# A vision-transformer tower on one core: packed 192-feature contraction, and cross-partition copies queued behind the stack transfers

## The chip, the cores and the metric

The kernel runs on one core of a Trainium2 chip. The metric is the device time of one execution in microseconds (us). Lower is better. The kernel before takes 2082.4 us (median of two runs, 2080.97 and 2083.84).

## The reference, cut to what matters

64 images of 224x224x3 become 14x14 = 196 tokens of 192 features each, then pass one attention layer and one routed-attention layer, both causal, both with a residual.

```
h = patches(images) @ W + b                      # 64 x 196 x 192, five shifted copies folded in
z = layernorm(h)
q, k, v = split(z @ w_attn + b_attn)             # 12 heads of 16
s = (q * 16**-0.5) . (k + rel)                   # causal, softmax over keys
h = h + (softmax(s) @ v) @ w_proj + b_proj
z = layernorm(h)
gate = top-2 weights from relu(z @ Wg1 + bg1) @ Wg2 + bg2      # 3 experts
q, k = z @ Wqk + bqk ; v_e = z @ Wv[e] + bv[e]   # 3 heads of 64; q_0 passes a 3-tap convolution
h = h + concat_e(w_e * softmax(q_e . k_e / 8) @ v_e) @ Wp + bp
```

All of it is float32. For the scores of the first attention the kernel splits each f32 number into three bf16 parts (high, middle, low) and stacks them over 96 partitions, so that one bf16 matmul carries six products of parts.

## The kernel before, in words

There are two phases. The **token phase** (the first 213 us) makes the tokens and stores them in DRAM. It is untouched but for the constants loaded at its end. The **main phase** is a software pipeline over images, written out by hand. In each step every engine runs a fixed list of pieces, each for another image, in stages one step apart: NEXT (load and first layer norm), A (q, k, v), B (first pass of scores, for the row maxima), C (second pass of scores with keys on partitions, exponentials, values, and, before, the output projection), DE (second layer norm, projections and gate of the second layer) and F (its attention and the last projection). A turn is four steps. Two turns are written out, 13 run in a loop, and the last turn with four drain steps is written out again. Engines are in order, so a wait holds back all that is queued behind it on that engine. The order of the lists is at the end of each engine's block (`for st in steps(pe)` and the like).

The pieces that the prediction speaks of:
- `a1`/`d1`/`y2`/`f3` turn normalized rows into feature-major form (four PE transposes each), ACT copies them out (L865).
- `a2` projects q, k and v (L615 `natural`, L623 `widths`), `d2` projects q, k, v and gate of the second layer, `cp` and `f4` are the two output projections (L615). The 192 features are two halves of 96, the bias is a 97th row.
- After `a2`: ACT takes the high part of q, DVE makes the rests and k + rel (L1077, L1083, L1090), ACT the middle parts (L865), POOL the low parts (L591, L594). SP then fills `qstack` and `kstack` with six DMAs each (L535, L539). The next step's `b_group` 0 waits for all of them.
- `b_group` (L629 masks, L633) and DVE's `max_b` (L1030, L1033); `c_group` (L639), ACT's exponentials (L879), POOL's causal zeros (L569), `p_group` (L730) on 32-column tiles of the array.
- `e1`/`f1` are the two passes of scores in the second layer. Each head has 64 features, padded to 128 partitions with zeros in `fkp`.
- DVE splits the row maxima into three parts, PE transposes them (`b4`, `e2`), and SP copies those of the first attention into three more rows of `qstack` (L548).

SP's list in a step is: tokens in (L520), twelve stack copies, result out (L543), maxima row (L548).

Of the kernel before, what the change touches and what calls it, by code (L numbers as in the profile page):

```python
# [5 lines left out]
ALU = mybir.AluOpType  # L6
ACT = mybir.ActivationFunctionType
AX_X = mybir.AxisListType.X
F32 = mybir.dt.float32
# [5 lines left out]
TB = T // 2  # L15
# [37 lines left out]
def variant(rc, cc, chunk):  # L53
# [8 lines left out]
W97 = dict(wq=2 * D, wk=2 * D, wv=2 * D, wproj=2 * D, fqk=2 * 3 * 128, fvg=2 * (D + GATE), wp=2 * D, rel=2 * T)  # L62
W128 = dict(ident=128, maskn=4 * TB, sel=E * TB, tokb=2 * D, conv=4, wg2=E * GATE, bg2=2 * E,
            keep=len(VARIANTS) * 4)


def columns(widths):
    at, out = 0, {}
    for name, w in widths.items():
# [5 lines left out]
C97, N97 = columns(W97)  # L75
# [11 lines left out]
    "X": [("b1", B, "maxn", 2), ("a2", A, "k_sum", 1), ("b2", B, "maxn", 4), ("b3", B, "maxn", 6),  # L87
          ("d2", DE, "conv_ready", 3), ("e1", DE, "fmaxn", 3)],
    "Y": [("f1", F, "fexp", 2), ("c1", C, "cexp", 2), ("c2", C, "cexp", 4), ("c3", C, "cexp", 6),
          ("c4", C, "cexp", 8), ("b4", B, "mT_ready", 1)],  # L90
    "Z": [("e2", F, "fmT_ready", 1), ("p", C, "y_read", 2), ("y1", C, "yn_ready", 1)],
    "W": [("a1", A, "xnT_ready", 1), ("d1", DE, "xn2T_ready", 1), ("f2", F, "comb_ready", 1),
          ("f3", F, "combT_ready", 1), ("f4", F, "res_ready", 1),
          ("y2", C, "ynT_ready", 1), ("cp", C, "h2_ready", 1)],
# [4 lines left out]
    xn_ready=1, xnT_ps=1, xnT_ready=1, q_ps=1, k_ps=1, v_ps=1, q_hi=1, k_sum=1, q_rest=1, k_hi=1, k_rest=1,  # L99
    q_mid=1, k_mid=1, q_lo=1, k_lo=1, v_ready=1,  # L100
    s_ps=3, maxn=6, m_parts=1, mT_ps=1, mT_ready=1,
    st_ps=4, cexp=8, cmasked=8, pv_done=4, y_ps=1, y_read=2, ynat_ps=1, yn_ready=1, ynT_ps=1, ynT_ready=1, proj_ps=1,
    h2_ready=1, xn2_ready=1, xn2T_ps=1, xn2T_ready=1, f_ps=1, fq_ready=1, fk_ready=1,
    conv_ready=3, fv_ready=1, logit_in=1, gmax_in=1, gexp=1, top_in=1, texp=1, w_ready=1, fs_ps=1, fmaxn=3, fm_parts=1, fmT_ps=1,
    fmT_ready=1, fst_ps=1, fexp=2, fmasked=2, comb_ps=1, comb_ready=1, combT_ps=1, combT_ready=1, fin_ps=1, res_ready=1,
    var_ready=1, rstd_ready=1, var2_ready=1, rstd2_ready=1)

OWN = dict(norm=4, norm2=4, max=3, fmax=3, comb=2, conv=3, gate=3, gate2=9, yn=1, top=2)  # L110


# [1266 lines left out]
```

## Time and profile before

| | |
|---|---|
| runs | 2083.84 and 2080.97 us |
| the profiled execution | 2079.17 us, its span 2077.1 us |
| mean granted PE clock | 0.954 |
| busy share of the span | PE 93%, DVE 68%, ACT 37%, POOL 29% |
| chain that ended last | PE 81%, issue 4%, ACT 2%, DVE 1%, SP's queue 1% |
| instructions | 48511 |
| HBM traffic | 53.21 MB read, 19.27 MB written |

PE is busy almost throughout, and the chain of work that ended last lies on it for four fifths of the span. In the 600 us from 400 on DVE is busy for 452 us, ACT for 259 and POOL for 198. SP computes nothing. Its queue time, the time to issue a DMA, stands in the timeline and in the chain as SPq.

### The profile page before, as it was taken

How to read it: one execution, taken by the hardware profiler on the slowest of the kernel's cores; microseconds unless marked ns; L12 is line 12 of the kernel's file. 1: busy time of each engine (PE TensorE's matmuls, PEld its weight loads, DVE VectorE, ACT ScalarE, POOL GpSimd, SP SyncE). 2: the span in 40 equal slices, each digit the busy share in tenths (PEclk: the TensorE clock that was granted, in tenths of full speed). 3: DMA queues.
4: the chain of work that ended last, by engine and by line, in shares of the span. 5: the costliest groups of instructions: out<-in, count | busy, mean ns of one | idle time of the engine just before them, and what ended most of it. 6: DMA issues, size and time to landing. Idle time of an engine off the chain costs nothing.

```text
span 2077.1 us, 48511 instructions
## 1 busy us (share of the span) xinstructions
PE 1924.9 (93%) x16688; PEld 1726.1 (83%) x16688; DVE 1421.9 (68%) x4631; ACT 774.2 (37%) x1921; POOL 594.2 (29%) x1550
## 2 busy tenths in 40 slices
PE   7999389999898989898989989898989899999997
PEld 7999368888787878787878878787878788888876
DVE  7211258888686868686877868686868777788743
ACT  0000134444343444343444434344434344444431
POOL 2000123333232333232333323233323233333320
PEclk9999689999999999999999999999999999999977
DMA  7777111111111111111111111111111111111100
GB/s 279 251 250 243 48 42 45 47 48 48 35 48 49 48 41 48 34 49 49 48 49 41 47 35 48 49 48 40 48 35 49 49 48 49 38 48 48 44 15 9
DMA packets 135650, 134.49 MB, mean 65 GB/s; under 512 B 18961, under 2 KB 130321, under 8 KB 131217
## 3 DMA queue, kind: packets, MB, share of 16 engines
q1 hardware_dynamic: 121266, 121.61, 20.0%
q10 hardware_dynamic: 14144, 9.64, 1.4%
q8 instruction: 155, 2.54, 0.5%
q14 instruction: 85, 0.70, 0.1%
HBM read 53.21 MB, written 19.27 MB: 35 GB/s over the span
## 4 chain that ended last, share of the span: by engine, by line
PE 81%; issue 4%; ACT 2%; DVE 1%; SPq 1%; POOL 0%; DMA 0%; POOLq 0%; DVEq 0%
PE X L623 15%; PE Y L639 11%; PE X L615 10%; PE W L615 9%; PE X L633 8%; PE Z L730 8%; PE X L629 5%; PE W L667 5%; PE W L607 5%; PE Z L740 2%; PE Y L633 2%; ACT ynT L865 1%; PE Z L804 1%; SPq L535 0%; SPq L539 0%
## 5 line engine op out<-in xcount | busy, mean ns | idle before, releaser
L558 POOL TENSOR_TENSOR rstd<-vare,mhalf 98x2 f32<-98x2 f32 x128 | 88.1, 689 | 1034.3 <-DVE vare L1008 1034.3
L879 ACT ACTIVATE probs<-Y 98x490 f32<-98x490 f32 (+1 forms) x512 | 246.6, 535 | 209.8 <-PE Y L639 209.8
L1030 DVE TENSOR_REDUCE mx<-X 98x4 f32<-98x784 f32 x192 | 186.5, 971 | 176.0 <-PE X L633 173.3
L567 POOL TENSOR_TENSOR hold<-mhalf 98x1 f32<-98x1 f32 x640 | 143.1, 224 | 404.7 <-ACT probs L879 354.5
L569 POOL TENSOR_SCALAR_AFFINE_SELECT probs<-probs 98x294 f32<-98x294 f32 x512 | 227.2, 444 | 0.0
L629 PE MATMUL X<-maskn,ident 98*98 98x196 bf16 (+3 forms) x768 | 131.7, 278 | 88.9 <-issue 63.8
L730 PE MATMUL Z<-probs,vaug 98*32 98x196 f32 (+1 forms) x3072 | 186.4, 299 | 3.2 <-POOL probs L569 3.2
L623 PE MATMUL X<-xnT,w 97*96 97x196 f32 (+1 forms) x1024 | 184.9, 333 | 0.0
L623 PEld LDWEIGHTS X<-xnT,w 97*96 97x96 f32 (+1 forms) x1024 | 169.8, 166 | 4.8
L633 PEld LDWEIGHTS X<-kstack,qstack 96*98 96x98 bf16 x1536 | 130.9, 132 | 44.6 <-issue 35.2
L730 PEld LDWEIGHTS Z<-probs,vaug 98*32 98x32 f32 x3072 | 113.6, 111 | 57.8 <-issue 20.4
L639 PE MATMUL Y<-qstack,kstack 99*98 99x196 bf16 (+1 forms) x1536 | 148.6, 233 | 3.1 <-ACT fprobs L871 2.1
L623 PE MATMUL X<-xn2T,w 97*128 97x196 f32 (+1 forms) x768 | 151.0, 347 | 0.0
L319 PE MATMUL Y<-weff,xts 128*128 128x192 f32 x768 | 132.9, 331 | 15.1 <-DVE weff L386 15.1
L319 PEld LDWEIGHTS Y<-weff,xts 128*128 128x128 f32 x768 | 128.3, 194 | 15.1 <-DVE weff L386 15.1
L633 PE MATMUL X<-kstack,qstack 96*98 96x196 bf16 (+1 forms) x1536 | 139.6, 237 | 0.0
L629 PEld LDWEIGHTS X<-maskn,ident 98*98 98x98 bf16 x768 | 69.4, 125 | 84.0 <-issue 70.0
L623 PEld LDWEIGHTS X<-xn2T,w 97*128 97x128 f32 (+1 forms) x768 | 131.2, 196 | 9.6 <-issue 0.6
L639 PEld LDWEIGHTS Y<-qstack,kstack 99*98 99x98 bf16 x1536 | 116.0, 126 | 26.2 <-ACT fprobs L871 2.4
L639 PE MATMUL Y<-fq,fkp 128*98 128x196 f32 (+1 forms) x768 | 123.4, 317 | 0.0
L639 PEld LDWEIGHTS Y<-fq,fkp 128*98 128x98 f32 x768 | 115.6, 188 | 3.1
L667 PE MATMUL W<-vf,fprobs 98*98 98x65 f32 x1152 | 115.6, 257 | 2.6 <-POOL fprobs L569 2.0
(127 smaller groups left out, 3787.4 us busy)
## 6 DMA issues: line engine op xcount, KB each, us to landing
qstack<-qparts SPq DMA_DIRECT2D x384, 73.5 KB, 2.6
kstack<-kparts SPq DMA_DIRECT2D x384, 73.5 KB, 2.6
xts<-xt SPq DMA_DIRECT2D x24, 1152.0 KB, 5.4
ha<-h_tokens SPq DMA_DIRECT2D x64, 147.0 KB
out<-res SPq DMA_DIRECT2D x64, 147.0 KB
h_tokens<-hos ACTq DMA_DIRECT2D x96, 96.0 KB, 3.7
xts<-xe SPq DMA_DIRECT2D x8, 1152.0 KB, 5.6
wraw<-wtok SPq DMA_DIRECT2D x5, 576.0 KB, 6.1
```

Source lines behind the costliest of these rows:

```text
L319: mm = nc.tensor.matmul(to, x[:, c, n], weff[:, variant(rc, cc, c), :], start=(c == 0), stop=(c == CHUNKS - 1))
L567: nc.gpsimd.tensor_tensor(hold[:, n:n + 1], mhalf[:, 0:1], mhalf[:, 1:2], ALU.subtract)
L569: nc.gpsimd.affine_select(out=own_blocks, in_=own_blocks, compare_op=ALU.is_ge, fill=0.0, base=0, pattern=[[0, E], [1, TB]], channel_multi ...
L615: mm = nc.tensor.matmul(to[0:TB, b * width:(b + 1) * width], xT[0:contract(half), half, b * TB:(b + 1) * TB], w[0:contract(half), half, :] ...
L623: mm = nc.tensor.matmul(to, w[0:contract(half), half, at:at + m], xT[0:contract(half), half, :], start=(half == 0), stop=(half == 1))
L629: return nc.tensor.matmul(to, ident16[0:TB, 0:TB], table[:, 0:n], start=start, stop=False, skip_group_check=True)
L633: return nc.tensor.matmul(to, keys_or_queries, others, start=False, stop=True, skip_group_check=True)
L639: mm = nc.tensor.matmul(Y[0:TB, bank, col:col + T - b * TB], keys[:, b * TB:(b + 1) * TB], queries[:, b * TB:T], start=(j, b) in ((0, 0), ...
L667: mm = nc.tensor.matmul(to, fprobs[:, bank, col:col + TB], vf[:, k, kb, e, :], start=(kb == 0), stop=(kb == b))
L730: mm = nc.tensor.matmul(Z[rows, bank, at + b * TB:at + T], vaug[:, k, b, h, :], probs[:, g, pb, col:col + T - b * TB], start=(b == 0), sto ...
L879: nc.scalar.activation(probs[:, g, bank, 0:USED[bank]], Y[0:TB, bank, 0:USED[bank]], ACT.Exp).then_inc(sem["cexp"], 1)
L1030: nc.vector.tensor_reduce(mx[:, 1, 4 * g:4 * g + 4].rearrange("p (a b) -> p a b", a=2), X[0:TB, 0:2, 0:2 * T].rearrange("p a (h j) -> p a ...
```

## The change

The main phase is rebuilt.
- **Contraction.** The 192 features are stored as rows 0 to 127 and rows 64 to 191, so each projection is one 128-row matmul and one 64-row matmul on the lower or upper half of the array. The side matmuls of different halves are issued next to each other. Biases leave the matmul (added to the key table, by ACT's scale and shift, or by POOL to the residual). Transposes write 128 instead of 96 rows.
- **Second attention.** Heads are no longer padded. Two of them sit on partitions 0 to 63 and 64 to 127, and the third has its queries on the lower and its keys on the upper half. Two new DMAs a step (`crossings`) copy half of each to the other half, and `e1` waits for them.
- **q and k together.** One 128 x 588 tile holds both, so there is one pass each for sum, high, rest, middle and low. Eight heads lie on 128 partitions and four on 64, so each of the 12 stack copies becomes two, 24 DMAs a step. SP queues crossings and maxima behind them.
- **Banks and groups.** First-pass scores run in four groups of three heads, `p_group` becomes three rounds of four heads with one matmul each in four column tiles, and the output projection moves from stage C to stage DE.
- **Engines.** Layer norm's last pass goes from DVE to ACT (`Identity` with scale and shift), and the splitting of maxima from DVE to POOL.

```diff
-                    if st.active(A):
-                        k = st.slot(A, QUAD)
-                        wait_ready(sp, st, "st_ps", A, back=QUAD)
-                        wait_ready(sp, st, "q_lo", A)
-                        for b, part in enumerate((0, 0, 0, 1, 1, 2)):
-                            sp.dma_start(qstack[b * HD:(b + 1) * HD, k], qparts[:, st.slot(A, 2), part, :]
-                                         ).then_inc(stack_in[k], 16)
-                        wait_ready(sp, st, "k_lo", A)
...
+                def stacks(st):
+                    k, j = st.slot(A, QUAD), st.slot(A, 2)
+                    wait_ready(sp, st, "st_ps", A, back=QUAD)
+                    wait_ready(sp, st, "qk_lo", A)
+                    for b, (qpart, kpart) in enumerate(zip((0, 0, 0, 1, 1, 2), (0, 1, 2, 0, 1, 0))):
+                        rows = slice(b * HD, (b + 1) * HD)
+                        for stack, part, eight, four in ((qstack, qpart, slice(0, T), slice(0, ED)),
+                                                         (kstack, kpart, slice(T, 2 * T), slice(ED, 128))):
+                            sp.dma_start(stack[rows, k, 0:8], parts[:, j, part, eight]).then_inc(stack_in[k], 16)
+                            sp.dma_start(stack[rows, k, 8:HEADS], parts[four, j, part, 2 * T:3 * T]
+                                         ).then_inc(stack_in[k], 16)
+                def crossings(st):
+                    k = st.slot(DE, 2)
+                    wait_ready(sp, st, "f2_ready", DE)
+                    sp.dma_start(across[LOW, k], fqk2[HIGH, k, FIRST]).then_inc(across_in[k], 16)
+                    sp.dma_start(across[HIGH, k], fqk2[LOW, k, LAST_ROWS]).then_inc(across_in[k], 16)
...
+                    if st.active(A):
+                        stacks(st)
+                    if st.active(DE):
+                        crossings(st)
+                    if st.active(B):
+                        maxima(st)
+                    if st.active(F):
+                        store(st)
...
+                def e1(st):
+                    st.wait_bank(pe, sem, "X", "e1")
+                    k = st.slot(DE, 2)
+                    pe.wait_ge(across_in[k], st.pair(DE) * 32 + 32)
...
+                def project(st, xT, w, wide, width, first_wait, done, done_wide, bias):
...
+                    for c in range(3):
+                        whole_part(to[c], sides[c], weights[c], x, c in (0, 2))
+                    st.wait_bank(pe, sem, "W0", first_wait)
+                    tokens = [W[0:TB, 0, b * width:(b + 1) * width] for b in range(2)]
+                    for b in range(2):
+                        whole_part(tokens[b], HIGH, block_rows(xT, b), wide, b == 0)
...
+                    side_part(to[0], sides[0], weights[0], x)
+                    side_part(to[2], sides[2], weights[2], x).then_inc(sem[done], 1)
+                    side_part(to[1], sides[1], weights[1], x).then_inc(sem[done], 1)
+                    for b in range(2):
+                        side_part(tokens[b], HIGH, block_rows(xT, b), wide).then_inc(sem[done_wide], 1)
...
+                def lows(st):
...
+                    wait_ready(pool, st, "qk_mid", A)
+                    nc.gpsimd.tensor_tensor(parts[:, k, 2, :], qkrest[:, :], parts[:, k, 1, :], ALU.subtract
+                                            ).then_inc(sem["qk_lo"], 1)
```

How the order changes. On SP, in a step of the loop before (the second number of a shape such as 16x6x392 is the count of heads or head pairs in a row of the stack):

```order
L535 DMA qstack<-qparts 16x6x392 [waits q_lo,st_ps]
L535 DMA qstack<-qparts 16x6x392 x5
L539 DMA kstack<-kparts 16x6x392 [waits k_lo]
L539 DMA kstack<-kparts 16x6x392 x5
L543 ISA [waits res_ready]
L543 DMA out<-res 98x2x192
L548 DMA qstack<-mT 3x12x196 [waits mT_ready]
```

On SP now, the first and the last of the 24 stack copies of a step and what follows (rows 258 to 281 of the list are all stack copies; the ones between are left out here by ending the first fence):

```order
L613 DMA qstack<-parts 16x8x196 [waits qk_lo,st_ps]
L614 DMA qstack<-parts 16x4x196
L613 DMA kstack<-parts 16x8x196
L614 DMA kstack<-parts 16x4x196
L613 DMA qstack<-parts 16x8x196
```

```order
L613 DMA kstack<-parts 16x8x196
L614 DMA kstack<-parts 16x4x196
L620 DMA across<-fqk 64x98 [waits f2_ready]
L621 DMA across<-fqk 64x98
L625 DMA qstack<-mT 3x12x196 [waits mT_ready]
L631 ISA [waits res_ready]
L631 DMA out<-res 98x2x192
```

Twelve copies became 24, each of half the bytes on average, and two copies that a piece of the same step waits for stand behind them. On PE, around the first scores of the second layer (`e1`), before:

```order
L740 MATMUL Z<-w,yT 98x128 x5
L151 ISA
L629 MATMUL X<-maskn,ident 98x2x98 [waits fq_ready,conv_ready,fk_ready]
L629 MATMUL X<-maskn,ident 98x98
L629 MATMUL X<-maskn,ident 98x294
L633 MATMUL X<-fkp,fq 98x196
L633 MATMUL X<-fkp,fq 98x98
```

On PE now, `e1` at the end of a step, then `y1` and `b_group` 0 of the next:

```order
L788 MATMUL X<-maskn,ident 98x196 [waits conv_ready,fz_read,across_in0]
L788 MATMUL X<-maskn,ident 98x98
L788 MATMUL X<-maskn,ident 98x294
L788 MATMUL X<-fk,fq 98x196 x2
L788 MATMUL X<-fk,fq 98x98 x2
L788 MATMUL X<-across,fqk 98x98
L788 MATMUL X<-fqk,across 98x98
L953 MATMUL W<-w,yT 98x128 [waits y_read,res_ready]
L953 MATMUL W<-w,yT 98x128 x5
L788 MATMUL X<-maskn,ident 98x3x98 [waits stack_in3,fmaxn]
```

`e1` has gained a wait for a DMA of its own step, and everything of the next step on PE, `a2` among it, is queued behind `e1`.

## Rows read from the trace of the kernel before

**Rows 1.** The page's first part: busy us, share, instructions.

```profile
PE 1924.9 (93%) x16688; PEld 1726.1 (83%) x16688; DVE 1421.9 (68%) x4631; ACT 774.2 (37%) x1921; POOL 594.2 (29%) x1550
```

**Rows 2.** Chain in order of time, a step (start us, us, what).

```profile
1001.98 0.66 PE Z L740 x6
...
1003.13 1.01 PE X L633 x8
...
1005.15 1.52 PE W L615 x8
...
1008.18 1.51 PE Y L639 x12
1009.69 0.52 PE Y L633 x6
1010.21 1.48 PE X L615 x8
1011.69 2.67 PE X L623 x16
1014.35 0.39 PE Y L639 x6
...
1020.04 0.64 PE Z L730 x12
1020.69 0.52 PE Y L639 x6
...
1022.19 2.20 PE X L623 x12
1024.39 1.52 PE X L615 x8
...
1031.29 1.52 PE W L615 x8
```

**Rows 3.** POOL's low part of q, line 591: ns min/median/max, first and last start.

```profile
L591 POOL TENSOR_TENSOR qparts<-qrest,qparts x64: 922/931/952, 228.1 to 1966.4; 96x392 bf16<-96x392 f32 x64
```

**Rows 4.** Timeline of SP's queue, one step (start us, us, line).

```profile
1022.00 3.81 SPq L535 DMA_DIRECT2D qstack<-qparts  x6
1025.85 3.79 SPq L539 DMA_DIRECT2D kstack<-kparts  x6
1029.95 0.36 SPq L543 DMA_DIRECT2D out<-res  x1
1030.37 0.78 SPq L548 DMA_DIRECT2D qstack<-mT  x1
```

**Rows 5.** Chain in order of time, second step of the main phase.

```profile
236.31 2.41 DMA kstack<-kparts
...
238.85 0.86 PE X L629 x3
239.71 1.00 PE X L633 x8
...
242.24 2.88 PE X L615 x8
...
249.90 0.93 POOL qparts L591
```

**Rows 6.** Windows there: PE, PEld, DVE, ACT, POOL busy, PEclk, DMA share, GB/s.

```profile
234.00:238.00 4.00, 0.00 (x0) 0.00 (x0) 0.00 (x0) 0.00 (x0) 0.00 (x0) 0.50 0.43 118
244.00:246.00 2.00, 2.00 (x8) 1.78 (x7) 0.00 (x0) 0.49 (x1) 0.00 (x0) 0.52 0.00 0
246.00:248.00 2.00, 2.00 (x14) 1.87 (x12) 0.53 (x1) 0.49 (x1) 0.00 (x0) 1.00 0.00 0
```

**Rows 7.** Chain in order of time, around the loop's end.

```profile
1085.11 2.37 issue
...
1087.85 2.61 issue
```

**Rows 8.** Groups by line and shape: xcount, busy us, mean ns, idle us before.

```profile
L1030 DVE TENSOR_REDUCE mx<-X 98x4 f32<-98x784 f32 x192 | 186.5, 971 | 176.0 <-PE X L633 173.3
```

More of the change, by code:

```diff
@@ L72, in columns @@
     return out, at
-C97, N97 = columns(W97)
+CT, NT = columns(TABLES)
 C128, N128 = columns(W128)
@@ new lines, in _ @@
+                    dve.wait_ge(consts_ready, 16)
+                    for n in range(PARTS):
+                        one = w128[0:PARTS, C128["ident"].start + n:C128["ident"].start + n + 1]
+                        if n == 0:
+                            nc.vector.tensor_scalar(fvgb16[:, :], split16[:, 0, :], one, None, ALU.mult
+                                                    ).then_inc(consts_ready, 1)
+                        else:
+                            dve.wait_ge(consts_ready, 16 + n)
+                            nc.vector.scalar_tensor_tensor(out=fvgb16[:, :], in0=split16[:, n, :], scalar=one,
+                                                           in1=fvgb16[:, :], op0=ALU.mult, op1=ALU.add
+                                                           ).then_inc(consts_ready, 1)
@@ new lines, in zeros_like, with split @@
+                def zeros_like(x):
+                    return nought[:, 0:x.shape[1] * x.shape[2]].rearrange("p (a h) -> p a h", a=2)
+                def split(negative, rest, to, done, o):
+                    o.mark(nc.gpsimd.tensor_tensor(to[:, :, 0, :], negative, zeros_like(negative), ALU.add))
+                    o.wait()
+                    o.mark(nc.gpsimd.tensor_tensor(rest, negative, to[:, :, 0, :], ALU.subtract))
+                    o.wait()
+                    o.mark(nc.gpsimd.tensor_tensor(to[:, :, 1, :], rest, zeros_like(rest), ALU.add))
+                    o.wait()
+                    nc.gpsimd.tensor_tensor(to[:, :, 2, :], rest, to[:, :, 1, :], ALU.subtract
+                                            ).then_inc(sem[done], 1)
@@ L620, in widths @@
[L620 to L630 removed]
+                            at = slice(k * T + b * TB, k * T + (b + 1) * TB)
@@ L817, in _ @@
                     if full[F]:
+                        e2(st)
+                    if full[DE]:
+                        y2(st)
+                    if full[B]:
+                        b_group(st, 1)
+                    if full[F]:
                         f1(st)
+                    if full[DE]:
+                        cp(st)
                     if full[A]:
```

964 lines of the change are left out of this document (539 added, 425 removed).

## The prediction

> **What bounds the kernel now.** I read the busy shares first, then the chain of waits in order of time, then SP's queue in the timeline, and last the start of the main phase, where the pipeline is empty. PE is busy 93% of the span and DVE 68% [rows 1]. In the chain a step lies almost wholly on PE: the output projection starts at 1005.15 and again at 1031.29, so a step is 26.15 us, with no wait worth naming [rows 2]. The loop's end adds two gaps of 2.37 and 2.61 us, once in four steps [rows 7]. The first low part of q starts at 228.1 and the 64th at 1966.4 [rows 3]: 63 periods in 1738.3 us, 27.6 us each, with 228.1 us ahead of them and 110.7 behind. The sum below is made in these three parts.
>
> SP needs 3.81 and 3.79 us for six stack copies each, so 0.63 us per copy and 7.6 us for twelve, and the maxima row costs 0.78 [rows 4]. In a full step this is hidden: the projection of q and k ends at 1014.35 [rows 2], the copies start at 1022.00 and end at 1029.64 [rows 4], and the scores that need them start after 1031.29 + 1.52 = 1032.8 [rows 2]. Where nothing hides it, at the start, the chain runs through it: the last copy lands 2.41 us after its issue and only then PE begins its masks [rows 5].
>
> **The change, part by part.**
> *PE's own work* falls. For one step, by columns: the first projections cost 1.48 + 2.67 us for twelve matmuls [rows 2], some 0.34 each. Now there are five full matmuls and five half ones. If lower and upper halves run side by side, three rounds of half ones are left, and eight slots of 0.34 us give 2.75 (saves 1.4). The second layer's, 2.20 + 1.52, goes to about 3.1 with two added bias matmuls (saves 0.6). The two output projections, 1.52 each, go from four slots to three (saves 0.8 together). The padded scores, 1.51 in `f1` and as much in `e1` (1.01 for two of its three heads) [rows 2], go to about 0.85 each if two heads share the array (saves 1.3). The value product, 0.64 a group for four groups, goes to three rounds (saves 0.6). Sixteen transposes with 128 for 96 columns of weights add some 0.4. The step falls by 4.3, to about 22 us. If no two tiles overlap, it stays at 26.
>
> A row shows what tiles do: six value matmuls in 32 columns take 0.64 us where six padded f32 matmuls of the same widths take 1.51 [rows 2], so tiles of the array do overlap. The six key scores behind them take 0.52 us, against 0.39 elsewhere [rows 2]: 0.13 us to change the tiling. The Trainium skill (TensorEngine Tiling, Key Properties) says that changing the tiling mode drains the engine, and this row agrees. Some eight changes on the path below would add 1.0 us a step and 60 us in all. I leave them in the range.
>
> *DVE* loses the last pass of both norms and the splitting of maxima, and its longest operation, 971 ns for 784 columns [rows 8], is cut into four smaller groups at about the same sum. From 68% it doesn't become the bound. ACT and POOL gain a few us each, from 37% and 29% [rows 1]. All of this lies beside SP's queue, so I cost it at nothing; were the queue gone, PE would again be the cover.
>
> *SP* is the part that decides. It issues 24 stack copies a step, not 12, and `e1` now waits for two crossing copies that stand behind them. All of the next step is behind `e1` on PE, its `a2` too, and the next stack copies wait for that `a2`. This is a closed circle, and its length is the period:
> 1. From the start of `e1` to the end of the next `a2`. PE has stood idle by then, and after such a pause the clock is granted at 0.50, until 7.2 us after work begins (238.85 to 246) [rows 5, 6]. At 1.2 GHz the pieces are: `e1` 2.1 (masks 0.6, and 0.75 of scores doubled), `y1` 2 x 0.66 = 1.3 [rows 2], `b_group` 0 three quarters of 0.86 + 1.00 = 1.4 [rows 5], `c_group` 0 2 x 0.39 = 0.8, `a1` and `e2` 1.3. That is 6.9. Then at 2.4 GHz `y2` 0.5, `b_group` 1 0.65, `f1` with its maxima 1.35, `cp` 1.05, `a2` 2.75: 6.3. About 1 us of waiting for DVE's maxima and the split on POOL is added: **14.2**.
> 2. From `a2` to the low parts. Before, 1014.35 to 1022.00 = 7.65 [rows 2, 4]. The five passes are 588 columns and not 392, but one each instead of two: **8.2**.
> 3. 24 issues at 0.63 [rows 4]: **15.2**. The copies are the same kind, many short runs gathered into 16 rows, 128 and 64 runs against 96. No row has these two shapes. The nearest rows are 0.36 us (the result, whose shape is the same on both sides) and 0.78 (the maxima, a gather too) [rows 4], and I take 0.63, that of the stack itself. By the bounds this term is 8.6 to 18.7.
> 4. Two crossings: one issue of 0.4 and the landing of the second, 2.4 [rows 5]: **2.8**.
>
> Sum 40.4 us a step against 27.6. The stack wait of `b_group` 0 ends earlier than `e1`'s, so it adds nothing.
>
> **The sum.** Before the first low part: 228.1, plus 6 for larger tables and about twenty small operations of DVE: 234. Three steps of filling, without `e1`: 21.8 each before (low parts at 228.1 and 249.9) [rows 3, 5], plus 7.6 for twelve more issues and some 3 for longer passes: 98. Sixty full periods: 2424. Thirteen loop ends at 5.0 [rows 7], on PE's part of the circle: 65. Behind the last low part 110.7 [rows 3], plus 18 of issues and landing, less 30 for PE work that is now smaller or already done: 99. Together 2920. The execution shown is 2079.17 against a median of 2082.4, which is 0.2% and changes nothing.
>
> **Rivals.**
> *The queue is cheap.* A copy costs as little as the result's 0.36 + 0.04 [rows 4]: the circle is 34.8 and the time some 2580. For it: each copy is smaller. Against it: all 384 + 384 stack copies cost 0.6, and the maxima row, with the fewest bytes, costs most.
> *PE stays the bound, and the kernel gets faster.* This needs the circle below PE's 22 us and loop ends. At full clock parts 1 and 2 are some 19 us and part 4 is 2.8. At 0.25 us a copy the circle is 27.8, which is no change. Only below 0.15 does PE's work decide: 234 + 63 x 24.5 + 105 = about 1880. This is also what follows if issue time counts for little. The Trainium skill (DMA: Bandwidth & Descriptors, on issuing engines) calls the sequencer's time to start a DMA "usually small relative to the DMA itself". Here twelve issues take 7.6 us and one landing 2.4 [rows 4, 5], so I give it little.
> *Slower still.* The half tiles do not overlap (3 us on the circle) and the clock stays at 0.50 until `a2` is done (3.5): period 47, time 3310. For it: the engine will be idle a third of each step.
> *The change does nothing.* That the wait of `e1` is always over, with 24 issues hidden: the same threshold of 0.25 us a copy, time 2080.
>
> **How the numbers follow.** The forecast 0.70, the cheap queue 0.11, slower still 0.13, PE the bound 0.04, no change 0.02. The predicted time is 2920. Its own range is the clock part (3 us a step either way) and 0.55 to 0.72 us a copy (2 us), so some 2650 to 3180. With the cheap queue's time the range is 2540 to 3200, and leaves out the two smallest cases, most of "slower still" and a little of the forecast. Two per cent is about what this kernel's measurement tells from no change. Slower by over 2%: 0.94. Within 2%: 0.02. Faster: 0.04.
>
> **What would show it.** In the changed profile SP's queue should be busy some 18 us of each 40, with 24 copies near 0.63 us in a row. PE's longest waits should be on `e1`'s masks, for the crossing copies, 10 us or more a step, the granted clock should read near 0.50 at the start of each burst, and PE's busy share should fall below 70%. The steps are wrong if copies cost under 0.4 us, if PE waits at `b_group` 0 or at `e2` and not at `e1`, or if the value product and the projections take as long as before.

## The result and the profile after

The changed kernel takes **2998.4 us** (median of 2 runs, 2998.36 to 2998.49) against 2082.4: **1.440 times as long** (95% interval 1.437 to 1.444). The forecast was 2920, with a range of 2540 to 3200. The profiled execution has a span of 2995.4 us. Executions of e2 and e9 below fell into a faster and a slower state, and only the faster ones are compared.

The first part of its page answers to [rows 1], and under it stands the page's first line on the chain that ended last, share of the span by engine:

```profile
PE 2038.5 (68%) x16628; PEld 1649.1 (55%) x16628; DVE 1281.7 (43%) x3943; ACT 845.8 (28%) x1985; POOL 884.3 (30%) x2315
...
PE 32%; SPq 22%; issue 18%; POOL 12%; ACT 4%; DVE 3%; DMA 3%; POOLq 0%; DVEq 0%; ACTq 0%
```

PE's share falls from 93% to 68%. Its busy time is 114 us more than before, with 60 matmuls fewer, and its granted clock is lower: 0.765 on average, against 0.954. And the chain now runs 22% of the span through SP's queue.

SP's queue in one step, in the timeline (start us, us, line), answers to [rows 4]:

```profile
1604.45 0.64 SPq L613 DMA_DIRECT2D qstack<-parts  x1
...
1608.34 1.32 SPq L613 DMA_DIRECT2D kstack<-parts  x1
...
1619.97 0.60 SPq L614 DMA_DIRECT2D kstack<-parts  x1
1620.61 0.59 SPq L620 DMA_DIRECT2D across<-fqk  x1
1621.25 0.60 SPq L621 DMA_DIRECT2D across<-fqk  x1
1621.89 0.79 SPq L625 DMA_DIRECT2D qstack<-mT  x1
```

24 stack copies stand in a row, 0.60 us each with 0.04 between, and one, the seventh, takes 1.32. The crossings come after them. The chain of waits through the same step, in order of time (start us, us, what), answers to [rows 2, 5]:

```profile
1603.10 1.28 POOL parts L694
...
1620.61 0.59 SPq L620
...
1621.25 1.84 DMA across<-fqk
...
1623.13 2.62 PE X L788 x17
...
1632.14 1.52 PE Y L788 x17
1633.66 1.32 PE W L788 x8
1634.98 1.19 PE Z L788 x6
...
1637.68 0.32 PE W L788 x2
...
1642.61 0.70 ACT parts L1075
...
1643.53 0.84 POOL probs L679 x2
1644.38 1.26 POOL parts L694
```

It is the circle of the prediction: low parts, 24 issues, crossings, `e1` (L788, X, x17), the next step's first projections (Z, x6) and the next low parts, 41.28 us later. PE's row for `e1` says how long it stood idle before, and in the table of waits (us in total, times, longest us; 600 to 2600 us) the same wait stands under two names:

```profile
1623.13 0.73 PE L788 MATMUL X<-maskn,ident 98*98 98x196 bf16 x3 [9.27 <-DMA across<-fqk]
```

```profile
PE X L788 <- DMA across<-fqk: 333.4, 34, 10.5
PE X L788 <- issue: 116.9, 12, 10.8
```

Together that is 9.8 us in each of 46 steps. Windows (columns as in [rows 6]) give the clock around such a wait, and in another step, one that holds the loop's end:

```profile
1616.00:1620.00 4.00, 0.00 (x0) 0.00 (x0) 0.00 (x0) 0.00 (x0) 0.00 (x0) 0.52 0.25 58
1623.00:1629.00 6.00, 5.87 (x36) 4.94 (x37) 2.52 (x7) 0.00 (x0) 1.55 (x6) 0.50 0.27 78
1631.00:1645.00 14.00, 14.00 (x128) 12.01 (x129) 10.85 (x33) 7.39 (x16) 7.77 (x19) 1.00 0.00 1
1528.00:1546.00 18.00, 14.99 (x83) 11.82 (x84) 6.56 (x21) 3.10 (x8) 3.97 (x12) 0.50 0.11 29
```

The clock is 1.2 GHz (0.50) when PE begins again and stays there 6 to 7 us in most steps, but 18 us in the step of the last row.

The low part's line gives the three parts of the sum, as [rows 3] did (ns min/median/max, first and last start):

```profile
L694 POOL TENSOR_TENSOR parts<-qkrest,parts x64: 1288/1297/1306, 230.3 to 2873.9; 128x588 bf16<-128x588 f32 x64
```

### The profile page after: what moved, and what is told of

Read it like the earlier page. It is cut to its first block, busy times and chain, and to the rows that moved or that the text cites. A ratio compares the mean times of both kernels' runs of the same rounds, so it can differ in the third digit from the quotient of the medians.

```text
span 2995.4 us, 50396 instructions
## 1 busy us (share of the span) xinstructions
PE 2038.5 (68%) x16628; PEld 1649.1 (55%) x16628; DVE 1281.7 (43%) x3943; ACT 845.8 (28%) x1985; POOL 884.3 (30%) x2315
## 4 chain that ended last, share of the span: by engine, by line
PE 32%; SPq 22%; issue 18%; POOL 12%; ACT 4%; DVE 3%; DMA 3%; POOLq 0%; DVEq 0%; ACTq 0%
SPq L614 11%; SPq L613 10%; PE X L788 10%; PE Z L788 5%; PE W L788 5%; PE Y L788 5%; POOL probs L679 3%; PE W L953 3%; POOL parts L694 2%; DMA across<-fqk 2%; ACT probs L1092 2%; PE W L879 2%; PE W L784 2%; POOL h L708 2%; POOL rstd L660 1%
## 5 line engine op out<-in xcount | busy, mean ns | idle before, releaser
L788 PE MATMUL X<-maskn,ident 98*98 98x294 bf16 (+2 forms) x704 | 175.8, 351 | 645.9 <-DMA across<-fqk 381.2
L788 PEld LDWEIGHTS X<-maskn,ident 98*98 98x98 bf16 x704 | 80.5, 156 | 680.8 <-DMA across<-fqk 390.6
L1317 DVE TENSOR_REDUCE fmx<-X 98x2 f32<-98x392 f32 (+3 forms) x256 | 81.3, 381 | 770.7 <-PE X L788 770.7
L1253 DVE TENSOR_REDUCE mxb<-X 98x5 f32<-98x490 f32 (+1 forms) x512 | 291.8, 612 | 133.5 <-PE X L788 133.1
L676 POOL TENSOR_TENSOR hold<-mhalf 98x1 f32<-98x1 f32 x320 | 63.2, 198 | 550.0 <-ACT probs L1092 303.9
L788 PE MATMUL Z<-probs,vaug 98*32 98x196 f32 (+1 forms) x3072 | 183.4, 396 | 0.2
L1427 DVE TENSOR_TENSOR res<-W,h 98x384 f32<-98x384 f32 x64 | 35.7, 558 | 327.8 <-PE W L788 327.8
L788 PE MATMUL X<-kstack,qstack 96*98 96x196 bf16 (+1 forms) x1536 | 169.9, 256 | 0.0
L788 PE MATMUL Y<-qstack,kstack 99*98 99x196 bf16 (+1 forms) x1536 | 169.0, 254 | 0.4 <-ACT probs L1092 0.4
L788 PEld LDWEIGHTS X<-kstack,qstack 96*98 96x98 bf16 x1536 | 160.2, 148 | 6.6
L788 PE MATMUL Z<-xnT,tables 128*128 128x196 f32 (+1 forms) x768 | 158.4, 384 | 0.6 <-ACT xnT L1075 0.6
L788 PEld LDWEIGHTS Y<-qstack,kstack 99*98 99x98 bf16 x1536 | 138.3, 145 | 16.8 <-issue 16.0
L788 PEld LDWEIGHTS Z<-probs,vaug 98*32 98x32 f32 x3072 | 110.1, 145 | 64.9 <-issue 24.9
L329 PE MATMUL Y<-weff,xts 128*128 128x192 f32 x768 | 131.9, 329 | 15.2 <-DVE weff L404 15.2
L788 PE MATMUL W<-tables,combT 128*98 128x192 f32 (+1 forms) x512 | 140.3, 494 | 2.4 <-DVE gl L1305 1.7
L788 PE MATMUL Z<-xn2T,tables 128*128 128x196 f32 (+1 forms) x768 | 140.8, 355 | 0.7 <-ACT xn2T L1075 0.7
L788 PEld LDWEIGHTS Z<-xnT,tables 128*128 128x128 f32 (+1 forms) x768 | 116.4, 208 | 36.1 <-issue 35.2
L329 PEld LDWEIGHTS Y<-weff,xts 128*128 128x128 f32 x768 | 127.4, 192 | 15.2 <-DVE weff L404 15.2
```

The source lines that it names most:

```text
L329: mm = nc.tensor.matmul(to, x[:, c, n], weff[:, variant(rc, cc, c), :], start=(c == 0), stop=(c == CHUNKS - 1))
L676: nc.gpsimd.tensor_tensor(hold[:, n:n + 1], mhalf[:, 0:1], mhalf[:, 1:2], ALU.subtract)
L788: return nc.tensor.matmul(to, stationary, moving, start=start, stop=stop, skip_group_check=True)
L1253: nc.vector.tensor_reduce(mxb[:, g, 5 * bank:5 * bank + blocks], X[0:TB, bank, 0:blocks * TB].rearrange("p (n j) -> p n j", n=blocks), AX_ ...
L1317: nc.vector.tensor_reduce(to, x, axis, ALU.max).then_inc(sem["fmaxn"], 1)
```

## The experiments

All are edits of the changed kernel except e7, which edits the kernel before. A ratio is to the kernel before, run on the same chip. "A step" is the time between two first stack issues on SP's queue, read from its timeline. For the changed kernel 47 of the 60 full steps lie between 39.6 and 44.7 us, nearly all at 41, and 13 at 47 to 48, ten with a loop's end in them and three next to such a step. Diffs are cut to the lines that matter ("..." marks a cut).

### e1: the crossings ahead of the stacks

```diff
+                    if st.active(DE):
+                        crossings(st)
                     if st.active(A):
                         stacks(st)
-                    if st.active(DE):
-                        crossings(st)
```

> One edit: SP issues the two crossing copies ahead of the 24 stack copies, all else as in the changed kernel. Theory Q (the circle through SP's queue: e1 waits behind the 24 copies): e1's wait is gone and the next wait is that of b_group 0 for the stack copies. The circle loses e1 (2.6 us) and y1 (1.45 us) and one 0.6 us issue, and may gain up to 1.3 us because the crossings now stand ahead of the stack copies: 36 to 38 us a step against 40.9 outside the loop's ends, so some 2740 us (2700 to 2830). Rival S (SP's total issue time is what matters, not the order): SP issues the same copies, so the time stays within 50 us of 2998. Rival P (the way on PE, DVE and POOL from e1 to a2 sets the step): e1 starts early but the time falls by under 100 us.

Measured: 2967.9 us, ratio 1.425 (1.421 to 1.429), only 30 us less, where some 2740 were expected. By its time alone this is what rivals S and P named, as if the order did not matter. The trace says otherwise. SP's timeline and PE's waits:

```profile
1538.87 0.52 SPq L620 DMA_DIRECT2D across<-fqk  x1
...
1540.22 0.62 SPq L613 DMA_DIRECT2D qstack<-parts  x1
```

```profile
PE X L788 <- DMA kstack<-parts: 336.4, 47, 8.7
```

The crossings wait for `f2`, which ScalarE writes only after the second layer's projections, and now the 24 stack copies wait behind them. `e1` is off the circle, but the rest of PE's order as far as `d2` has come onto it, and the scores of `b_group` 0 wait 7.2 us a step for the stacks. One head-of-line wait had been traded for another, so the run does not tell the theories apart.

### e2: twelve copies fewer

```diff
+                            if isinstance(st.image(A), int) and st.image(A) < QUAD:
                                 sp.dma_start(stack[rows, k, 8:HEADS], parts[four, j, part, 2 * T:3 * T]
```

The counts that the engines wait for are lowered to match. From the fifth image on the edit leaves out the stack rows of heads 8 to 11, which then hold those of older images.

> From the fifth image on the twelve four-head stack copies (24.5 KB each) are left out, so heads 8 to 11 use old rows; the twelve eight-head copies (49 KB each) and everything else stay. Theory Q: 12 issues of 0.64 us leave the circle, 7.7 us a step over 56 steps: 2998 - 430 = 2570 us (2530 to 2620), PE's wait at e1 falls from 10 us to 2 or 3. Rival B (the bytes or the runs the DMA engines move set it): a third of the bytes goes, so 5 us a step, and the eight-head issues should cost more than 0.64 each. Rival P: under 100 us.

Measured: 2490.6 us (a second execution took 2530.8, and the trace is of that one), 508 less than the changed kernel. 60 steps of 7.7 us would be 460, and 2530 to 2620 had been expected. `e1` still waits for the crossings, but not long (600 to 2400 us):

```profile
PE X L789 <- DMA across<-fqk: 67.4, 37, 3.0
```

With 30.8 us under "issue" that is 1.9 us in each of 52 steps. Twelve copies taken away give back their issue time and a little more, so their price lies on the path that sets the end. A third of the bytes is gone too. The remaining 49 KB copies still cost 0.60 us each (median), not more than 0.64 as rival B had it, but it is e7 that holds the bytes constant.

### e3 and e8: the pause filled, to keep the clock up

```diff
                     if full[DE]:
+                        if full[A]:
+                            for _ in range(WARM):
+                                nc.tensor.matmul(X[0:TB, 1, 400:512], ident[0:TB, 0:TB], ident[0:TB, 0:112],
+                                                 start=True, stop=True)
                         e1(st)
```

WARM is 40 in e3 and 50 in e8.

> 40 f32 matmuls (98 x 98 by 112 columns, 0.19 us each at full clock, into unused PSUM columns) are added in PE's pause ahead of e1, so PE is not idle there; nothing depends on them. Theory Q with its clock term: the pause of 10 us is filled for 7.5 us, the clock stays granted at 1.00, and e1 to a2 runs 3.5 us faster in most steps and up to 9 us in the steps behind the loop's end: 2998 - 60 x 4 = 2750 us (2680 to 2830). Rival D (from e1 to a2 PE waits for DVE's maxima, the split on POOL and ACT anyway): the clock is 1.00 and the time falls by under 60 us. If the clock stays at 0.50 in spite of the added matmuls, the time stays or grows and the term is left open.

> The changed kernel with 50 instead of 40 idle matmuls (f32, 98 by 98 by 112, into unused columns) on TensorE ahead of e1, 0.2 us each at full clock, so that its pause before e1 (9 to 10 us) is filled wholly, where with 40 it had 2 to 3 us left and the granted clock still fell to 0.50 just after e1 began. Clock term as predicted (6.9 us of pieces at half clock would take 3.5): 39 us a step, 2790 us (2720 to 2880), with the granted clock at 1.00 from e1 to a2. Rival (the clock falls in any case, or the added matmuls overrun the wait): above 2950.

Measured: e3 3024.5 us (3005.7 to 3043.4), e8 2985.9 (2974.0 to 2997.7). Neither gave the gain (2750 and 2790 had been expected), although the mean granted clock rose from 0.765 to 0.859 and 0.874. Windows of e3, then of two steps of e8:

```profile
1518.00:1523.00 5.00, 3.09 (x30) 2.71 (x30) 0.00 (x0) 0.00 (x0) 0.00 (x0) 0.94 0.24 61
1523.00:1527.00 4.00, 2.11 (x17) 1.84 (x14) 1.27 (x4) 0.00 (x0) 1.20 (x6) 0.50 0.33 87
```

```profile
1508.00:1528.00 20.00, 18.36 (x176) 15.61 (x175) 15.21 (x48) 8.92 (x20) 10.40 (x26) 1.00 0.08 22
1974.00:1976.00 2.00, 0.91 (x9) 0.64 (x8) 1.90 (x10) 1.49 (x4) 1.99 (x5) 0.86 0.00 0
1976.00:1982.00 6.00, 6.00 (x35) 4.48 (x33) 1.46 (x6) 1.56 (x4) 0.45 (x2) 0.50 0.00 0
```

In e3 PE pauses 1.91 us between the idle matmuls and `e1`, and the clock falls 1 to 2 us after `e1` began. In e8 the step whose `e1` begins at 1508 had 1.00 from there to the end of its projections: it took 39.6 us from low part to low part, 1.7 less than the 41.3 above. From the start of `e1` to the end of `a2` it took 12.7 us and not 14.9, and 1.64 us of that were waits for DVE and ACT, where 0.77 had stood before. So the clock was worth some 2 us of the circle in this step, and not 3.5.

In e8 the idle matmuls took 9.8 to 9.9 us, which is full speed, in 58 of 60 steps. In twelve steps they left no pause ahead of `e1` and no loop's end came behind it. In eleven of these `f1` still ran at full clock (0.75 us for its first scores), ten took 38.7 to 40.1 us and the eleventh, with longer idle matmuls, 41.7. Another twelve steps without a loop's end took 43.9 to 45.1. All had a pause of 0.35 to 1.49 us ahead of `e1`, and `f1` and the output projection ran at half clock. The last two rows are of such a step: pauses of 0.72, 0.57 and 1.09 us, then 0.50 through `f1` and the projections. Steps with a loop's end took 43.4 to 49.5. The long steps ate what the short ones saved. By its time e8 lies where its rival put it (above 2950), and the clock fell in spite of the added work, though not in every step.

### e4: the stacks by way of DRAM

Three copies write the parts to DRAM, the crossings follow, and twelve copies read them back into the stacks:

```diff
+                    for qk in range(2):
+                        sp.dma_start(rows8[j, qk].rearrange("p n t -> n p t"),
+                                     parts[:, j, :, qk * T:(qk + 1) * T]).then_inc(parts_out[j], 16)
...
+                    sp.wait_ge(parts_out[j], st.pair(A) * 48 + 48)
...
+                                sp.dma_start(stack[b0 * HD:(b0 + nb) * HD, k, heads].rearrange("p h t -> p (h t)"),
+                                             frm).then_inc(stack_in[k], 16)
```

> The stack rows go through DRAM: three copies write all parts (SBUF to DRAM), SP issues the two crossings while they land, then twelve copies (DRAM to SBUF, up to three blocks of rows each) fill the stacks, 15 instead of 24 plus one more landing; the result of the computation is the same. Theory Q: crossings leave the circle (4 us as in the first run) and the stack part goes from 24 x 0.64 + 1.95 = 17.3 us to 3 x 0.4 + 2.4 + 12 x 0.38 + 2.4 = 10.6 us: some 30 us a step, 2998 - 60 x 11 = 2340 us (2200 to 2450). If a copy with DRAM on one side costs 0.6 as one between SBUF tiles does: 13.7 us and 2520. Rival B: more bytes pass the DMA engines (rows written once more) and the time stays above 2800.

Measured: 2960.1 us, ratio 1.421 (1.417 to 1.425), far from the expected 2340, and in the range that rival B named. The chain, in order of time:

```profile
1505.09 4.34 DMA rows<-parts
...
1516.71 6.41 DMA kstack<-rows
```

The issues are fewer and some cheaper (0.41 to 0.94 us), but here a write to DRAM lands 4.3 us after its issue began and the last read 6.4 us, where a stack copy of the changed kernel takes 1.9 to 2.2 (medians). The way from low parts to stacks grew to 19 us. The expectation had taken [rows 5]'s landing of 2.41 us for a route on which no row had shown one. Whether the bytes make these landings long, e4 does not tell. That bytes are not what costs in the changed kernel is e7's result.

### e5: crossings and maxima on ScalarE's queue; e6: eight stack copies there as well

```diff
 @block.scalar
...
                         values_f(st)
+                        crossings(st)
                     if full[B]:
                         max_rows(st)
+                        maxima(st)
...
                     if full[C]:
                         exp_c(st, 3)
+                    if full[A]:
+                        stacks_act(st)
```

The last two lines are e6's alone: blocks 4 and 5 of the six, while SyncE issues 0 to 3. What ScalarE issues is taken out of SyncE's list.

> The two crossing copies and the maxima copy are issued by ScalarE's queue, right behind the operations that write their sources; SyncE keeps the loads, the 24 stack copies and the store. The first try with the crossings ahead of the stacks made the stacks wait for the second layer's f2; here neither waits for the other. Theory C (the period is a closed circle: low parts, 24 issues, landing, the first PE work that needs them, a2, low parts): b_group 0 closes it now, so two issues (1.3 us), e1 (2.6) and y1 (1.3 to 1.5) leave it, 5.4 us of 42.5: 2660 us (2600 to 2760), and PE's longest wait is b_group 0's for kstack. Rival T (what costs is the sum of the copies, whichever queue issues them and whoever waits): within 50 us of 2998.

> As the run before, and eight of the 24 stack copies (the last two of six feature blocks) go to ScalarE's queue, behind its last exponentials; SyncE issues 16. Theory C: SyncE's issues take 10.2 us instead of 15.4, ScalarE's 5.1 lie beside them, so the circle falls by 5 us more, to some 32: 2350 us (2280 to 2480). Rival T: as e5. Rival E (two queues that issue side by side slow each other, or ScalarE's held-up evictions cost what is saved): less than 2 us a step below e5.

Measured: e5 2885.5 us, ratio 1.385 (1.381 to 1.389); e6 **2442.0** us, ratio 1.172 (1.169 to 1.176). PE's waits for stacks from 600 to 2400 us, in e5 and in e6:

```profile
PE X L773 <- DMA kstack<-parts: 268.1, 44, 7.3
```

```profile
PE X L773 <- DMA kstack<-parts: 51.6, 39, 2.0
```

e5 was expected at 2660 (2600 to 2760), so its size missed. Its steps are of two kinds, about 37.1 us and about 40.8. The first is the expected length. In the second, 3.7 us longer, the clock stays at half as far as the projections: `f1` takes 2.78 us instead of 1.52, the output projection 2.42 instead of 1.32. There are some five of the second kind for each of the first. So e5's short steps bear the queue's term out, and what the clock took back was not in the expectation. e6 takes 443 us more away, with the same 24 copies and bytes, and lies in its expected range. That is 7.4 us a step, where eight issues at 0.64 are 5.1. The mean granted clock rose from 0.763 to 0.825, so part of the rest is probably the clock, which no run separates. Rivals T and E both fall. Side by side an issue still takes 0.59 to 0.63 us (medians by line), and the copies land 0.1 to 0.3 us later than in e5.

### e7: the kernel before, with 24 copies

```diff
-                            sp.dma_start(qstack[b * HD:(b + 1) * HD, k], qparts[:, st.slot(A, 2), part, :]
-                                         ).then_inc(stack_in[k], 16)
+                            for s in range(2):
+                                sp.dma_start(qstack[b * HD + 8 * s:b * HD + 8 * s + 8, k],
+                                             qparts[48 * s:48 * s + 48, st.slot(A, 2), part, :]
+                                             ).then_inc(stack_in[k], 16)
```

`kstack` is cut the same way, and the counts that the engines wait for are doubled.

> The kernel before, with nothing changed but its twelve stack copies cut into 24 (each block's 16 rows as twice eight, from 48 partitions each). Bytes and computation are the same. Theory C with a fixed price per issue (0.6 us): twelve more issues add 7.6 us; before, the last copy landed about 0.8 us ahead of need (1029.64 + 2.4 against 1032.8), so each of 60 steps grows by about 6.8 us, and PE's pause brings the half clock for some 2 us more: 2520 us (2440 to 2640). Rival B (the price goes with bytes or runs, a half copy costs about 0.32): 2080 to 2110.

Measured: **2713.0** us, ratio 1.302 (1.299 to 1.306). The same bytes and the same arithmetic, in twice as many pieces, cost 630 us in the old kernel. Rival B (2080 to 2110) falls, and the expected 2520 (2440 to 2640) was too low. SP's timeline, PE's wait and a window:

```profile
1539.37 8.55 SPq L536 DMA_DIRECT2D qstack<-qparts  x12
1547.96 8.49 SPq L542 DMA_DIRECT2D kstack<-kparts  x12
```

```profile
1520.94 0.86 PE L633 MATMUL X<-maskn,ident 98*98 98x196 bf16 x3 [8.28 <-DMA kstack<-kparts]
```

```profile
1521.00:1527.00 6.00, 6.00 (x31) 5.14 (x32) 3.93 (x20) 0.82 (x2) 0.69 (x1) 0.50 0.11 30
```

A half copy costs 0.71 us, not 0.32: the price is one per issue, and even a little above the whole copy's 0.63. The step is 37.5 us, 11.4 more than 26.15 [rows 2]. It can be worked out: 9.4 more of issues (17.04 - 7.60), less the 0.8 of slack, plus 3 for 6 us at half clock, 11.6. The expectation had 7.6 for the issues and 2 for the clock. The loop's ends, 8 us each in the kernel before, hide behind the longer wait.

### e9 and e10: every later stage one image later

```diff
-NEXT, A, B, C, DE, F = -1, 0, 1, 2, 3, 4
+NEXT, A, B, C, DE, F = -1, 0, 2, 3, 4, 5
```

e9 has this with e5's edit, e10 has it alone.

> The changed kernel with two edits: the crossing and maxima copies are issued by ScalarE's queue (as in e5), and every stage behind the first is one image later (stages 0, 2, 3, 4, 5 in place of 0, 1, 2, 3, 4), so the scores need stacks that were issued a whole step before. The stacks' four slots suffice for it. Computation and copies are the same; one step more of filling. Theory C (the time is lost in a closed circle through 24 issues, not in the issues themselves): no circle through SyncE's queue is left, SyncE has 17 us to issue in a step of 25, PE becomes the bound at 24 to 26 us a step (PE's own work at 2.4 GHz is 22 to 23): 2020 us (1940 to 2120), so perhaps below the kernel before. Rival T (24 issues a step cost what they cost wherever they stand; or the granted clock stays down because of the columns and tiles used now): above 2400.

> The same later stages, with crossings and maxima left in SyncE's queue behind the 24 stack copies, as in the changed kernel. Theory C with the circle as predicted, through e1: b_group 0 no longer waits for stacks, but e1 still waits for crossings behind the 24 copies of the same step, which wait for a2's low parts: period 41 to 43 us as in the changed kernel, 3010 us (2950 to 3070; one more step of filling). Rival G (it is b_group 0's wait that matters, and e1's is only where it shows): within 100 us of e9.

Measured: e10 **3012.7** us, ratio 1.448 (1.445 to 1.451), where 3010 had been expected. In e10 the scores have their stacks a whole step ahead, and nothing is gained, for `e1` still waits (600 to 2600 us):

```profile
PE X L788 <- DMA across<-fqk: 228.3, 24, 10.7
PE X L788 <- issue: 219.6, 23, 10.5
```

e9 2421.1 us (2389.4 to 2424.8, and one of 2435.5), ratio 1.157 (1.147 to 1.167). The expected 2020 missed, and rival T had named 2400 or more. Between e9 and e10 lies who issues the crossings and maxima, 590 us, so the first half of rival T, that 24 issues cost the same wherever they stand, is refuted. Its other half, that the clock stays down because of the columns and tiles used now, is not. No wait for a stack or a crossing is left in e9, so the circle through the queue is gone, and yet 340 us are missing to the kernel before. e9's timeline shows PE's waits in a step:

```profile
1586.85 0.25 PE L901 MATMUL W<-ident,mpad 98*72 98x98 bf16 x2 [2.39 <-POOL mpad L707]
1587.52 0.56 PE L769 MATMUL W<-w,comb 98*128 98x98 f32 x4 [0.42 <-ACT mT L1060]
...
1595.91 0.45 PE L773 MATMUL X<-maskn,ident 98*98 98x294 bf16 x2 [0.57 <-DVE fmx L1315]
...
1598.77 0.56 PE L769 MATMUL W<-w,yn 98*128 98x98 f32 x4 [1.09 <-ACT fmT L1060]
...
1615.76 0.25 PE L901 MATMUL W<-ident,mpad 98*72 98x98 bf16 x2 [2.39 <-POOL mpad L707]
```

This step takes 28.9 us, of which 4.5 are waits, so PE's work is 24.4. Its window from 1593 to 1614 reads 1.00, but the stretch ahead of it (1587 to 1593) 0.72, where the value product and `f4` take 1.4 us more than elsewhere, so at full clock it is 23.0. Steps at lower clock take 30.4, 34.5 and, at the loop's end, 36 to 41. With PE waiting only 4.5 us in four pieces the granted clock is still 0.825 on average.

### e11 and e12: the waits of e9

```diff
+                    if full[B]:
+                        split_b(st)
+                    if full[C]:
+                        causal_c(st, 3)
                     if full[A]:
                         lows(st)
-                    if full[B]:
-                        split_b(st)
-                    if full[C]:
-                        causal_c(st, 3)
```

This is GpSimd's order, e11's edit to e9. e12 also changes TensorE's (and puts `y2` behind `b_group` 1, ScalarE's `exp_c` 3 ahead of `max_rows`, and its maxima copy behind the turned values):

```diff
-                    if full[B]:
-                        bt(st)
-                    if full[F]:
-                        f3(st)
                     if full[C]:
                         c_group(st, 3)
                         p_round(st, 0)
                         p_round(st, 1)
+                    if full[B]:
+                        bt(st)
                     if full[F]:
+                        f3(st)
                         f4(st)
```

> As e9, with one edit in GpSimd's order: the split of the maxima and the last masks stand ahead of the low parts, no longer behind them. In e9 TensorE waits 2.39 us a step for mpad, the last part of that split, which stands behind the low parts (1.28 us), and DVE's pairwise maximum (2.0 us there, 0.2 at best) ends only with them. Theory W (what keeps e9 above the kernel before is four waits of TensorE per step, 2.39 + 0.42 + 0.57 + 1.09 us, and the clock that each of them can bring down): this wait shrinks to 0 to 1 us and the pairwise maximum to under 1 us, 2330 us (2260 to 2390). Rival K (the clock is down in stretches whatever the waits): only the wait itself is gained, 63 x 1.5 = 95 us at most, and the mean granted clock stays at 0.82.

> As e11, and in TensorE's order the transposes of the maxima and of the combined values stand behind the fourth key scores and two rounds of the value product (before: ahead of them), y2 behind b_group 1 (before: ahead of it), with ScalarE's fourth exponentials ahead of the copy of the maxima rows. Theory W: at most 1.5 us of waits are left in a step of 24.4 us of TensorE's work, the clock is granted at 1.00 for most of it: 2180 us (2060 to 2280), mean granted clock above 0.9. If no wait at all were left: 234 + 66 x 24.4 + 12 x 8 for the loop's ends + 100 behind = 2040, a little below the kernel before. Rival K: 2300 or more, mean clock below 0.85.

Measured: e11 2547.3 us, ratio 1.224 (1.220 to 1.228); e12 2468.7, ratio 1.184 (1.176 to 1.192). Both are slower than e9, and 2330 and 2180 had been expected. The wait in question went as expected (22.8 us are left of 123.1, from 600 to 2400), and so did the pairwise maximum's length (first row e9, second e11: ns min/median/max, first and last start):

```profile
L1258 DVE TENSOR_TENSOR mx<-mxb x64: 173/2016/2023, 277.4 to 2330.7; 98x12 f32<-98x12 f32 x64
```

```profile
L1258 DVE TENSOR_TENSOR mx<-mxb x64: 172/189/348, 277.9 to 2462.3; 98x12 f32<-98x12 f32 x64
```

But in e11 two other waits are new:

```profile
DVE stat L1226 <- DMA ha<-h_tokens: 162.9, 43, 8.1
```

```profile
PE X L773 <- DVE mxb L1251: 134.1, 37, 7.4
```

The low parts come later, so the 24 copies leave SP later, and the loads of the next tokens stand behind them. DVE, which takes its work in order, waits up to 8 us for those tokens and with it the maxima, whose banks PE needs. That is the third thing held up by the same 24 issues, after the crossings (the changed kernel, e10) and the stacks (e1, e5). In e12 the waits for mpad are gone altogether, those for DVE's maxima are 173 us in total, and the mean clock is 0.846 against e9's 0.825, where over 0.9 was expected. The expectation of both runs fell. e12's time and clock are those that rival K named (2300 or more, below 0.85), but since a new wait came in, the two runs do not decide between theories W and K.

## Why the prediction was right

The direction, the mechanism and the size came out: 78 us (2.7%) above the forecast, inside the range. Smaller steps of it missed, and most of them on the same side. By its terms:

| term | predicted | measured |
|---|---|---|
| ahead of the first low part | 234 | 230.3 |
| three steps of filling | 98 | 96.1 |
| sixty periods with their loop ends | 2424 + 65 | 2547.5 |
| behind the last low part | 99 | 121.5 |

The clean step of the chain above, 41.3 us, goes by the circle's four parts:

1. **`e1` to `a2`**: 14.2 predicted, 1623.13 to 1638.00 = **14.9**. The pieces come out by name: the clock at half for 6 to 7 us, `e1` 2.62 (2.1 predicted), a wait of 0.77 us, `f1` 1.52 (with its maxima, 1.35 predicted), the output projection 1.32 (1.05).
2. **`a2` to the end of the low parts**: 8.2 predicted, **7.7**. POOL has a share in it: ACT's middle parts end at 1643.31, but POOL is at its causal zeros behind the new bias addition (from 1641.65, 1.78 us), and the low part starts only at 1644.38.
3. **24 issues**: 15.2 predicted, **16.2** with the gap behind them. 0.64 apiece is right, but in 55 of the 64 steps one issue takes 1.0 to 1.9 us, which was not in the rows read.
4. **Crossings**: 2.8 predicted, **2.5**. The issue costs 0.59 and not 0.4, the landing 1.84 and not 2.4.

The sum misses by 0.9 us in this step, where the long issue alone is 0.7, and parts 2 and 4 offset part 1. Three more things were mis-sized. *Loop ends*: the 13 steps of 47 us cost 6.3 us each above 41, 82 us in all where 65 was in the sum, and it is not the 5.0 of gaps [rows 7] that makes them but a shorter gap (1.3 to 1.8 us) and a clock that stays at half for 18 us instead of 7. Three of the 13 have no gap of the loop's end and are as long, so the clock is the larger part. The kernel before shows it as well: its twelve steps with a loop's end take about 34.2 us against 26.15, 8 more and not 5, and its clock stands at 0.50 behind the gaps (1090 to 1094). The clock that stays down until `a2` belonged to the rival "slower still", and that half of the rival came true in one step out of five. *The tail* took 22 us more than taken. *The price of a copy* had the right number for a wrong reason: it was put down to the gathering of many runs into 16 rows, between bounds of 0.36 and 0.78. The crossings gather nothing, 64 rows to 64 rows, and cost 0.59 as well. Copies within SBUF cost 0.50 to 0.67 us in all the traces here (medians by line; the maxima row 0.77 to 0.79). Loads of tokens cost 0.32 to 0.36, the store of the result 0.35 to 0.51, and e4's copies to and from DRAM 0.40 to 0.94.

*PE's own work* was predicted to fall from 26.15 to 22 us. By e9 it is 23.0 at full clock. That the half tiles overlap is confirmed (the projections' ten matmuls take 3.0 us, 2.75 predicted, and three rounds of the value product 0.64 each), and the 1.0 us for changing the tiling, which had been left to the range, would have closed the gap; that it is this which fills it no run shows.

*That DVE, ACT and POOL cost nothing* held in the sum while the queue covered them, but for the 1.0 us of POOL in part 2, which the 8.2 had room for. And "were the queue gone, PE would again be the cover" was **wrong**: in e9 PE waits 4.5 us a step for POOL, ACT and DVE, and with the clock that falls after it the step is 30 us and more. No run came near the third rival's 1880 us.

*The rival of cheap issues* is settled by e7, which changes only the number of issues: 12 more cost 630 us in the old kernel. e2 agrees, 12 copies fewer give back 508 in the new one, but their bytes go with them. Beside it stands the sentence of the Trainium skill (DMA: Bandwidth & Descriptors, "Issuing engines are not separate DMA queues") that using several engines saves only the sequencer's time, "usually small relative to the DMA itself". What it saves is what it says, the issue time. Here that time is not small: 16.1 us of 24 issues against a landing of 1.9 to 2.2, and e6, which moves 8 of 24 to a second queue, gains 443 us on e5.

*What would show it*: copies near 0.63, PE below 70%, half clock at the start of each burst, and PE's longest waits on `e1`'s masks all came, the last with 9.8 us a step where 10 or more had been named.

What stays open: why the clock comes back after 7 us in one step and after 18 in the next, and what the last 340 us between e9 and the kernel before are made of, beyond 4.5 us of waits in every step. They may be the short waits and what the clock loses by them (W), or a clock that is down whatever the waits (K, and the rest of T). No version here beats the kernel before.

## What to carry to other kernels

Count the issues on a queue before the bytes: a transfer split in two may cost twice, and the price is paid by everything that stands behind it in program order, so put a small late copy that someone waits for on another queue (e10 to e9: 590 us). Before moving a wait, follow what the moved instruction itself waits for, since in an in-order queue it takes that wait along (e1, e11). And when a circle of waits sets the period, a gain on an engine within it pays only where no other engine and no lower clock fills it in again.

## What the hardware showed that was not expected

**A two-operand DVE operation is held by POOL.** The pairwise maximum over 98 by 12 elements takes 0.17 us at least, but mostly 2.0. In the changed kernel one starts at 1555.38 and ends at 1557.40, with POOL's low part (its group by line and shape: xcount, busy us, mean ns, idle before; then the timelines of DVE and POOL):

```profile
L1260 DVE TENSOR_TENSOR mx<-mxb 98x12 f32<-98x12 f32 x64 | 122.1, 1908 | 2.2
...
1555.38 2.02 DVE L1260 TENSOR_TENSOR mx<-mxb 98x12 f32<-98x12 f32 x1
...
1555.26 0.85 POOL L679 TENSOR_SCALAR_AFFINE_SELECT probs<-probs 98x294 f32<-98x294 f32 x2
1556.07 1.30 POOL L694 TENSOR_TENSOR parts<-qkrest,parts 128x588 bf16<-128x588 f32 x1
```

POOL's own bias addition on 98 by 384 takes 1.0 us at least and 1.8 mostly (median 1780 ns). The one at 1553.37 takes 1.79, with DVE's remainder of q and k (1553.53, 0.76 us) beside it. e11 put POOL's low parts behind the maxima, and the median fell from 2016 to 189 ns. The Trainium skill (SBUF — State Buffer, "SBUF: two separate sides") describes a port pair that DVE, with two inputs in SBUF, and GpSimd take by an exclusive lock for the whole instruction. The durations of e9 and e11 agree, except that the held operation also covers the operation of POOL ahead of the low part.

**One issue in a step takes up to three times as long.** Of 1536 stack issues in the changed kernel 55 take over 1.0 us, up to 1.91, where the median is 0.60. They are not scattered: 55 of the 64 steps have exactly one, and it is always the sixth, seventh or eighth copy. With twelve copies a step (e2) it is still one, in 50 of 64 steps, at the same places. What holds it up no run shows.

**e4's way through DRAM lands late.** 4.3 us for writes (147 KB each, median 3.6) and 6.4 to 6.8 for the last read, beside 1.8 to 2.6 (medians) for copies within SBUF. DRAM alone does not make it so: a 48 KB store of tokens lands in 1.9 us in the changed kernel (median).
